# A megakernel of a recurrent layer and a quantized feed-forward: own tiles only rounded at first, the recurrence and the gate moved back

## What was changed

While the own tiles come in they are only rounded and turned for the first product; their layer-normed rows are kept in SBUF (xno) and are transposed at n = 32 to 39, the other tiles at n = 41 to 55. 24 groups instead of 16 stand beside the own tiles, from three column blocks, with four sign buffers. The own tiles' mean and variance come from VectorE's statistics instruction instead of two ScalarE passes. The first 16 blocks of w1 are not summed when they first come; they are read again from n = 65 on, and ScalarE takes their absolute values with an accumulated sum. The projection moves to n = 56 to 59 and the recurrence to n = 61 to 124. The product of a head's result with C moves from GpSimd to VectorE. The gate's 16 chunks come after the last group, with two pairs of PSUM banks in turn, while the bias b1 and the first row tile are loaded. A number of SBUF tiles move for this.

```diff
 
 
 
-    EARLY = [[], [(0, 0), (0, 1)], [(0, 2)], [(0, 3), (1, 0)], [(0, 4), (1, 1), (1, 2)],
-             [(0, 5), (1, 3), (1, 4)], [(0, 6), (1, 5), (1, 6)], [(0, 7), (1, 7)]]
-    GROUPS = [g for tile in EARLY for g in tile] + [(ib, t) for ib in range(2, 16) for t in range(8)]
+    EARLY = [[(0, 0)], [(0, 1)], [(1, 0), (1, 1), (0, 2)], [(1, 2), (0, 3), (1, 3)],
+             [(2, 0), (2, 1), (0, 4), (1, 4)], [(2, 2), (2, 3), (0, 5), (1, 5)],
+             [(2, 4), (2, 5), (0, 6), (1, 6)], [(2, 6), (0, 7), (1, 7), (2, 7)]]
+    NE = sum(len(tile) for tile in EARLY)
+    GROUPS = [g for tile in EARLY for g in tile] + [(ib, t) for ib in range(3, 16) for t in range(8)]
     BLOCK_END = [max(n for n, g in enumerate(GROUPS) if g[0] == ib) + 1 for ib in range(16)]
...
+    def sign_of(n):
+
+        return 4 * (n // 8 + 1) + (n % 8) // 2 if n % 2 == 0 and n // 8 < 15 else None
+
+    def resum_of(n):
+
+        return (n - 65) // 4 if n >= 65 and n % 4 == 1 else None
+
+    def own_turn(n):
+        return n - 32 if 32 <= n < 40 else None
+
+    def other_factors_of(n):
+
+        if n in (32, 36):
+            return 8 + (n - 32) // 4
+        return 10 + (n - 44) // 2 if 44 <= n < 56 and n % 2 == 0 else None
+
+    def other_turn(n):
+        return 8 + (n - 41) // 2 if 41 <= n < 56 and n % 2 else None
+
+    def turn_of(n):
+        return own_turn(n) if own_turn(n) is not None else other_turn(n)
 
     def proj_step(n):
-        return n - 33 if 33 <= n < 37 else None
+        return n - 56 if 56 <= n < 60 else None
+
+    U0 = 61
 
     def unit_of(n):
 
-        return n - 38 if 38 <= n < 38 + 64 else None
-
-    def gate_of(n):
-        return n - 107 if 107 <= n < 123 else None
+        return n - U0 if U0 <= n < U0 + 64 else None
+
+    def weigh_of(n):
+        return (n - U0 - 4) // 2 if n >= U0 + 4 and (n - U0) % 2 == 0 else None
+
+    def ysum_of(n):
+        return (n - U0 - 6) // 2 if n >= U0 + 6 and (n - U0) % 2 == 0 else None
...
+
+    ORDER1 = [(q, True, False) for q in range(16)]
+    for n in range(NE, 128):
+        if sign_of(n) is not None:
+            ORDER1.append((sign_of(n), True, True))
+        if resum_of(n) is not None:
+            ORDER1.append((resum_of(n), False, False))
...
         xnT_ow = sb("xnT_ow", 70 * KB, 16 * TOWN, BF16)
 
+        xo = [sb(f"xo{i}", (166 + 8 * i) * KB, D, F32) for i in range(3)]
+        xno = [sb(f"xno{L}", (134 + 4 * L) * KB, D, BF16) for L in range(8)]
...
+        def gate_banks(c):
+            return pm[:, 3072:4096] if c % 2 else pm[:, 0:1024]
+
+        def spread_banks(c):
+            return pm[:, 2048:3072] if c % 2 else pm[:, 1024:2048]
...
-            for q in range(64):
-                if q >= 3:
-                    e.wait_ge(sgn1, q - 2)
-                    e.wait_ge(abs1, q - 2)
-                e.dma_start(out=w1f[q % 3][:], in_=w1_hbm[q]).then_inc(w1_in[q % 3], 16)
-
-            e.wait_ge(pg_done, 16)
-            e.wait_ge(sf_done, 16)
+            for i, (q, sign, summed) in enumerate(ORDER1):
+                if i < 2:
+                    e.dma_start(out=xo[i][:], in_=x_hbm[TOWN + i * 128:TOWN + (i + 1) * 128, :]).then_inc(xh_in[i], 16)
+                if i == 3:
+                    e.dma_start(out=xo[2][:], in_=x_hbm[TOWN + 256:TOWN + 384, :]).then_inc(xh_in[2], 16)
+                if i >= 3:
+                    e.wait_ge(sgn1, SIGNS1[i - 3])
+                    if SUMS1[i - 3]:
+                        e.wait_ge(abs1, SUMS1[i - 3])
+                    if RESUMS1[i - 3]:
+                        e.wait_ge(resum1, RESUMS1[i - 3])
+                e.dma_start(out=w1f[i % 3][:], in_=w1_hbm[q]).then_inc(w1_in[i % 3], 16)
+
+            e.wait_ge(f1_done, 128)
+            for i in range(4):
+                e.wait_ge(s1_out[i], 16 * 32)
...
-            e.wait_ge(abs1, 64)
+            e.wait_ge(abs1, 48)
+            e.wait_ge(resum1, 16)
             for t in range(8):
                 for c in range(4):
-                    if t == 0:
...
+            def resum(q):
+                i = REPLACE1[q]
+                e.wait_ge(*w1_ready(i))
+                e.activation(out=w1f[i % 3][:], in_=w1f[i % 3][:], func=AF.Abs,
+                             accum_out=aw1[:, q:q + 1]).then_inc(resum1, 1)
 
...
             for L in range(8):
-                if L < 4:
-                    sign1(2 * L)
-                    sign1(2 * L + 1)
+                if L < 7:
+                    sign1(3 + 2 * L)
+                    if L < 6:
+                        sign1(4 + 2 * L)
                 normed(L)
-                if L < 7:
-                    own_sums(L + 1)
-                evict_xn(L)
...
+            for n in range(NE, 128):
+                L, p, r = other_factors_of(n), proj_step(n), unit_of(n)
+                if n == NE:
                     e.wait_ge(const_in, 16 * 6)
                 if L is not None:
                     normed(L)
-                    if L >= 9:
-                        evict_xn(L - 1)
-                if n == 32:
-                    evict_xn(15)
                 if p is not None:
                     project(p)
                 if r is not None:
                     unit(r)
-                if c is not None:
-                    e.wait_ge(pg_done, c + 1)
-                    if c >= 1:
-                        e.wait_ge(yf_done, c)
-                    e.activation(out=gt[:], in_=pm[:, 3072:4096], func=AF.Sigmoid, bias=bgc[:, c:c + 1]).then_inc(gt_done, 1)
-                if n % 2 == 0 and n // 8 < 15:
-                    sign1(4 * (n // 8 + 1) + (n % 8) // 2)
+                if sign_of(n) is not None:
+                    sign1(sign_of(n))
+                if resum_of(n) is not None:
+                    resum(resum_of(n))
+                if turn_of(n) is not None:
+                    evict_xn(turn_of(n))
                 evict1(n)
+
+
+            for c in range(16):
...
+            def moments(L):
+
                 o = 24 * (L % 2)
-                e.wait_ge(x_in[L % 2], 16 * (L // 2 + 1))
-                e.reduce_max(out=ls[:, o + 2:o + 3], in_=xt[L % 2][:], axis=AX.X).then_inc(mm_done, 1)
-                e.tensor_reduce(out=ls[:, o + 3:o + 4], in_=xt[L % 2][:], axis=AX.X, op=ALU.min).then_inc(mm_done, 1)
-
-
-            extremes(0)
+                e.wait_ge(*xl_ready(L))
+                for j in range(4):
+                    e.bn_stats(out=bnb[:, 6 * j:6 * j + 6], in_=x_tile(L)[:, j * 512:(j + 1) * 512]).then_inc(bn_done, 1)
...
+            def weigh(h):
+
+                e.wait_ge(sc_done, 2 * h + 2)
+                if h == 0:
+                    e.wait_ge(C_set, 2)
+                d = d_t[(2 * h + 1) % 6]
+                e.tensor_mul(d[:], d[:], Cfm[:]).then_inc(yp_done, 1)
+
...
             def gate(c):
                 e.wait_ge(wg_in[c % 3], 16 * (c // 3 + 1))
                 if c == 0:
+                    e.wait_ge(ev1_dve, 64)
+                    e.wait_ge(ev1_act, 64)
+                elif c == 1:
                     e.wait_ge(ylo_set, 1)
...
                 else:
-                    e.wait_ge(gt_done, c)
+                    e.wait_ge(gt_done, c - 1)
                 for k in range(16):
                     for tc in range(2):
-                        m = e.matmul(bank(6 + tc), WgB[c % 3][:, k * 128:(k + 1) * 128],
+                        m = e.matmul(gate_banks(c)[:, tc * 512:(tc + 1) * 512], WgB[c % 3][:, k * 128:(k + 1) * 128],
                                      xnT_ow[:, k * TOWN + tc * 512:k * TOWN + (tc + 1) * 512],
                                      start=(k == 0), stop=(k == 15))
                 m.then_inc(pg_done, 1)
...
+                if c == 0:
+                    e.wait_ge(ylo_set, 1)
+                elif c == 1:
+                    e.wait_ge(dm_done, 64)
+                else:
+                    e.wait_ge(sf_done, c - 1)
                 for tc in range(2):
-                    m = e.matmul(bank(4 + tc), selst[:64, c * 128:(c + 1) * 128], yhl[:64, tc * 512:(tc + 1) * 512],
...
-                    turn(8 + (n - 17) // 2)
+            for n in range(NE, 128):
+                p, r = proj_step(n), unit_of(n)
+                if turn_of(n) is not None:
+                    turn(turn_of(n))
...
                     project(p)
                 if r is not None:
                     spread(r)
-                if 44 <= n < 44 + 64 and n % 2 == 0:
-                    y_sum((n - 44) // 2)
...
-                if c is not None:
-                    gate(c)
+                if ysum_of(n) is not None:
+                    y_sum(ysum_of(n))
                 group1(n)
-                if n == 125:
-                    e.wait_ge(sf_done, 16)
-                    e.wait_ge(al_v, 1)
-                    e.wait_ge(ones_set, 1)
-                    e.matmul(bank(4)[:, 0:1], onesf[:], alphas[:, 82:83], start=True, stop=True).then_inc(al_p, 1)
+            y_sum(31)
+            for c in range(16):
...
-                if L + 2 < 16:
```

(190 more changed lines are left out.)

143 lines of the change are left out of this document (39 added, 104 removed).

## The program it belongs to

```python
x = L0_attn_x                                # (4, 2048, 2048)
xn = layernorm(x)
# recurrent branch
p = xn @ Wx;  B, C, bias = p[:128], p[128:256], p[256:288]    # of the last axis
gate  = sigmoid(xn @ Wg + bg)
delta = softplus(bias[..., :, None] + B[..., None, :])        # (b, l, 32, 128)
h_t   = exp(delta_t * A) * h_{t-1} + delta_t ** 2             # along the sequence
y     = einsum('blhn,bln->blh', hs, C)[..., None] + xg * Dp
s     = (y * gate) @ Wo
# feed-forward branch: int8-rounded rows times the signs of the weights
def bit_linear(x, w, b):
    x_n = rms_norm(x);  scale = 127 / max|x_n|
    return (round(x_n * scale) / scale) @ (sign(w) * mean|w|).T + b
g = silu(bit_linear(gelu(bit_linear(xn, w1, b1)), w2, b2))    # w1 8192x2048, w2 2048x8192
out = x + s * g
```

## Where the time went without the edit

| | before |
|---|---|
| median of 3 runs | 1730.41 us (1724.95 to 1733.17) |
| the profiled execution: time | 1722.07 us |
| the profiled execution: span of the slowest core | 1720.5 us |
| spans of the 8 cores | 1705.7 to 1720.5 us |
| mean granted TensorE clock, slowest core | 0.899 |
| TensorE matmuls busy | 1370.3 us (80%) |
| VectorE busy | 1021.0 us (59%) |
| ScalarE busy | 850.0 us (49%) |
| GpSimd busy | 173.0 us (10%) |

### One profiled run, no edit

The page is one execution under the profiler, slowest core; times in us unless marked ns, Lnnn a source line. Parts: engine busy times, 40 slices in busy tenths (PEclk is TensorE's granted clock), DMA queues, the critical chain, the costliest instruction groups (busy, mean ns, idle before and its releaser), DMA issues.

```text
span 1720.5 us, 18947 instructions; the slowest of 8 cores (1705.7 to 1720.5 us)
## 1 busy us (share of the span) xinstructions
PE 1370.3 (80%) x6466; PEld 612.5 (36%) x6466; DVE 1021.0 (59%) x862; ACT 850.0 (49%) x736; POOL 173.0 (10%) x157
## 2 busy tenths in 40 slices
PE   0577689999999999999986677123999999999920
PEld 0333344333333333444433244122444444444410
DVE  5964562699999997333225578878633324333335
ACT  5753452688888884222115468878323233233211
POOL 0010110022222222000000000000001000010134
PEclk9788899999999999999988888555999999999965
DMA  6633963443344446573296745234845345454699
GB/s 198 228 102 116 271 233 116 135 147 147 147 147 147 147 147 195 120 150 74 62 256 149 203 146 188 98 113 158 294 155 210 147 147 199 164 200 145 186 265 286
DMA packets 92206, 289.78 MB, mean 168 GB/s; under 512 B 9040, under 2 KB 17360, under 8 KB 73232
## 3 DMA queue, kind: packets, MB, share of 16 engines
q1 hardware_dynamic: 48576, 196.17, 34.3%
q0 software_dynamic: 15088, 41.95, 10.7%
q10 hardware_dynamic: 28448, 50.46, 7.9%
HBM read 250.00 MB, written 56.62 MB: 178 GB/s over the span
## 4 chain that ended last, share of the span: by engine, by line
PE 57%; DMA 14%; DVE 11%; issue 11%; ACT 5%; ACTq 1%; SPq 0%; DVEq 0%; POOL 0%; POOLq 0%
PE pm L949 23%; PE pm L794 15%; PE pm L877 6%; DMA row<-S1sc 4%; PE pm L920 3%; PE pm L864 2%; DVE d L639 2%; DVE d L647 2%; DMA zb<-S2sc 2%; PE pm L842 2%; DMA out<-zb 2%; DMA xt<-x_sh 2%; DMA ssc<-sev 1%; PE pm L854 1%; DMA sin<-ssc 1%
## 5 line engine op out<-in xcount | busy, mean ns | idle before, releaser
L794 PE MATMUL pm<-sl,k1T 128*128 128x512 bf16 x2048 | 479.4, 391 | 30.6 <-ACT k1T L357 24.9
L949 PE MATMUL pm<-sg,k2T 128*128 128x512 bf16 x2048 | 442.2, 379 | 1.8 <-ACT k2T L464 1.8
L794 PEld LDWEIGHTS pm<-sl,k1T 128*128 128x128 bf16 x2048 | 196.7, 100 | 314.3 <-issue 107.7
L949 PEld LDWEIGHTS pm<-sg,k2T 128*128 128x128 bf16 x2048 | 200.3, 98 | 243.3 <-issue 1.9
L739 DVE TENSOR_REDUCE aw<-w2f 128x1 f32<-128x2048 f32 x64 | 145.5, 2284 | 194.7 <-DMA w2f<-w2blk 194.6
L474 ACT ACTIVATE sg<-w2f 128x2048 bf16<-128x2048 f32 x62 | 118.4, 1910 | 268.0 <-PE pm L949 259.8
L935 PE MATMUL pm<-eyeb_t,k2c 128*128 128x128 bf16 x512 | 54.7, 285 | 127.1 <-DVE k2c L733 98.6
L507 DVE TENSOR_REDUCE aw<-w1f 128x1 f32<-128x2048 f32 x64 | 144.9, 2267 | 5.2 <-DMA w1f<-w1blk 5.2
L920 PE MATMUL pm<-WoB,yfB 128*128 128x512 bf16 x512 | 121.0, 401 | 25.5 <-ACT sev L417 18.6
L298 ACT ACTIVATE sl<-w1f 128x2048 bf16<-128x2048 f32 x64 | 120.8, 1898 | 4.9 <-ACT ev L312 2.6
L877 PE MATMUL pm<-xnT_ow,WgB 128*128 128x512 bf16 x512 | 113.1, 379 | 0.0
(11 more groups left out here) (109 smaller groups left out, 1274.8 us busy)
## 6 DMA issues: line engine op xcount, KB each, us to landing
w1f<-w1blk SPq DMA_DIRECT2D x64, 1024.0 KB, 5.0
w2f<-w2blk SPq DMA_DIRECT2D x64, 1024.0 KB, 4.8
S1sc<-ev ACTq DMA_DIRECT2D x128, 256.0 KB, 2.3
row<-S1sc SPq DMA_DIRECT2D x32, 1024.0 KB, 7.5
xt<-x_sh POOLq DMA_DIRECT2D x16, 1024.0 KB, 6.8
WgB<-Wg POOLq DMA_DIRECT2D x16, 512.0 KB, 5.2
WoB<-Wo POOLq DMA_DIRECT2D x4, 2048.0 KB, 24.9
ssc<-sev ACTq DMA_DIRECT2D x32, 256.0 KB, 4.9
```

The lines of the kernel that those rows point to most:

```text
L794: m = e.matmul(bank(n % 4), k1T[:, k * TOWN + t * 128:k * TOWN + (t + 1) * 128], sl[ib % 2][:, k * 512:(k + 1) * 512], start=(k == 0), sto ...
L949: m = e.matmul(bank(t), k2T[t][:, ic * 128:(ic + 1) * 128], sg2[q % 6][:, c * 512:(c + 1) * 512], start=(ic == 0), stop=(ic == 63))
```

## Forecast, written ahead of the run

The path to the end was taken to run through the first row tile: projection 309 us, first unit 370, recurrence end 716, gate end 841, 60 earlier than 901, less 8. From 1730 that gave 1678 us, range 1650 to 1708.

## On the chip

Run time went down by 3.2%.

The changed kernel takes 1674.32 us (median of 4 runs, 1673.35 to 1676.56), the kernel before 1731.79 us beside it. The ratio is 0.9683, with a 95% interval of 0.9651 to 0.9714: 3.2% faster. The profiled execution took 1676.56 us, its slowest core 1674.7 us (before 1722.07 and 1720.5). The two profiled executions lie 46 us apart, the medians 57 us, because the profiled one of before was quicker than its median by 10 us and that of after slower by 2; what follows accounts for the 46.

What follows compares the result with a forecast made beforehand.

Steps and rivals of the forecast that it cites:

- The start of the projection: Projection was to start near 309 us, not 264: 24 more groups cost 85 us, of which 40 fill waits.
- 61 us: From the projection's start to the recurrence's first unit: the same 61 us as before, so first unit near 370 us.
- The pace of the recurrence: VectorE paces: two units stay at 10.81 us, 64 take 346; ended contention (1.22 us) pays for the moved multiplication (about 1.2).
- The gate: After the last groups: 16 chunks at 6.91 us plus about 0.45 for spreading, 118 us, ending at 841 us.
- fuller DMA: Behind the gate's end: 8 us taken back from the 60 us gain for a fuller DMA.
- the row tile's gain: First row tile, about 901 us before: 60 us earlier, less 8 taken back; all behind it stays as it is.
- The strongest way to the other side: Scan stays slow (38 us), none of the 24 groups fills a wait (40 us): about 1756 us; chance of slower 0.06.

## Review

### Why the prediction was right

The forecast was 1678 us, 52 us less than the 1730 it set out from; measured were 1674 us, 57 us less than the 1732 beside it. Between the two profiled executions, from which all the moments below are read, the difference is 46 us.

**The main cause.** The first row tile of the second half is ready 40 to 49 us earlier (its first quarter is scaled at 845.1 us instead of 885.1, its last at 852 instead of 900.9), and all behind it keeps its length: from there to the second product's start 302 us in both, then 518 against 520 us. That moment comes earlier for two reasons, each confirmed by taking it away. First, 24 groups of the first product stand beside the own tiles, and the eight beyond the former 16 cost nothing there: with 16 groups there, as before, the changed kernel took 1702.8 us, 28 us more, and the projection (the product by Wx, which the recurrence needs) started 27.9 us later. VectorE keeps up in that stage because the first 16 sums of w1 have left it: with these sums put back the kernel took 1697.7 us, and the last own tile came 26.6 us later. Second, the 8 MB of the bias and the first row tile are loaded while the gate runs: with these loads put behind the gate it took 1694.3 us, 20 us more, with 37.0 us of load in the open. The three differences, 28, 23 and 20 us, add up to more than the whole 57; the first two act on the same stage. Other parts of the change were not taken back one by one. One of them is a rival for a share of the first reason: the layer-normed rows of the own tiles, for which TensorE waited three times, 17.9 us, between the own tiles of the kernel before, are turned later now. But the changed kernel has four waits there for the rounded rows instead, 16.8 us, so this alone would explain little; what it is worth was not measured.

**The start of the projection** was forecast at 309 us and came at 304. The term said that of 85 us of groups newly placed ahead of it, 40 would fill waits of TensorE; on balance 45 did. That the size came so close is luck, since it was a guess; the reason was right: from 45 to 135 us TensorE is busy 73.3 us instead of 62.6, and the groups run at a granted clock of 0.89 and 0.96 instead of 0.76 and 0.89. That second part was not in the sum. The sum then let 61 us pass from there to the first unit of the recurrence, as "the same" as before; no row shows 61. It took 52.8 us in the kernel before and 52.8 in the changed one, so this term was 8 us too long.

**The other tiles** were not priced by themselves. From 240 to 296 us the chain of waits goes in a ring for each of them, not over TensorE; in the changed kernel:

```profile
251.74 0.52 POOL ls L1029
252.26 7.44 DMA xt<-x_sh
259.79 2.48 DVE bnb L591 x4
262.32 0.05 issue
262.44 0.28 DVE ls L595
...
263.18 0.52 POOL ls L1029
263.70 6.65 DMA xt<-x_sh
```

GpSimd issues the next tile's load only behind the power (its step in the row's 1/sqrt of the variance) of the tile before, so load, statistics and power follow one another, in 11.4 us for this tile. A load issued a tile earlier was not tried.

**The pace of the recurrence** was forecast unchanged at 10.81 us per two units and came out at 10.61, but the reason given missed half of the change. The forecast said: VectorE's scan is slow (3.56 us) because of GpSimd's multiplication, so moving the multiplication to VectorE ends that and pays for itself. The contention is real, but the move was not needed to end it. With the multiplication put back on GpSimd the changed kernel took 1670.6 us (1674.3 with it on VectorE), with scans of 2.36 us. The reason is that the recurrence now begins at an odd step, so that GpSimd's multiplication falls beside the reduction of w1. The kernel before, with only its recurrence moved by one step, had scans of 2.28 us, a pace of 10.05 us, and took 1713.8 us, 1% less than before. So the multiplication on VectorE is no gain: it takes 1.20 us per two units of what the shift had freed. With it back on GpSimd two units still took 10.71 us, over ScalarE's steps, which now hold the 16 repeated blocks; that these are what keeps it from 10.05 is argued, not tested. The Trainium skill, page "SBUF — State Buffer", section "Who interferes with whom", says that a VectorE instruction with two SBUF inputs contends with a GpSimd instruction that reads SBUF, and that a reduction never does on this chip. The traces agree: the scan, with two inputs in SBUF, grew from 2.28 to 3.62 us beside GpSimd, the reduction stayed at 2.26 us.

**The gate** was sized too small: 118 us were forecast and 138 us measured. The sum took 6.91 us for a chunk and 0.45 for the spreading of y, as if the weights were always there. Undisturbed chunks followed one another in 7.55 us, which is 3 us of the 20. The rest are two waits for weights, 5.14 and 7.22 us, and the two chunks behind them, in 9.92 and 8.55 us instead of 7.08, with a granted clock of 0.71 and 0.81 (1.00 between them):

```profile
732.04 9.92 PE L932 MATMUL pm<-xnT_ow,WgB 128*128 128x512 bf16 x32 [5.14 <-DMA WgB<-Wg]
...
772.35 8.55 PE L932 MATMUL pm<-xnT_ow,WgB 128*128 128x512 bf16 x32 [7.22 <-DMA WgB<-Wg]
```

A chunk's load took 10.3 us (median) instead of 5.1 before; with the loads of the bias and the row tile behind the gate it took 6.3, so most of it is theirs. With these loads moved behind the gate its last chunk starts 12.1 us earlier. So hiding 37 us of loads costs 12 us and is still worth 20.

**The errors cancelled, which is luck.** At the gate's start the kernel was 19 us ahead of the forecast (704 against 723 us): 5 from the projection's start, 8 from the 61 that were 53, 5 from the recurrence, 348 us instead of 353 with the groups behind it. The gate gave 20 us back, so that its end, 842 us, was forecast within a microsecond. A further 8 us were set aside for a fuller DMA behind it. The last quarter was scaled 10 us after the gate's end, but not for DMA: the loads had landed, and the scale and the four scalings follow one another on VectorE:

```profile
845.05 9.14 DVE L752 SCALAR_TENSOR_TENSOR row<-row,a1col,b1B_t 128x2048 f32<-128x2048 f32 x4 [0.24 <-DVE a1col L743]
```

So that term was right in size for a wrong reason. In these traces the row tile's gain is 49 us where 52 were forecast.

**The strongest way to the other side**, 1756 us, had two conditions: the scan stays slow, and no early group fills a wait. Neither came about, though the new step number would have avoided the first without the move.

### What to carry to other kernels

Work that fills an engine's waits is free while the engines that feed that stage have room: here 8 extra groups were free with 36 us of VectorE's sums deferred; with all 24 groups kept and the sums back in the stage the kernel lost 23 us, and the deferral of the sums alone, taken from the kernel before, gave 5 us. Before moving work off an engine because a neighbour slows down beside it, look at the two timelines: the pair may only have to be placed beside another instruction, and a shift by one step of the plan gave 1% with no work moved. When loads are hidden under a stage that streams its own weights, price that stage with its weights arriving late.

### What the runs showed of the hardware

- GpSimd's multiplication of two 128x1024 f32 tiles in SBUF takes 2.37 us beside the scan and 2.36 us beside the reduction; it is VectorE's scan that takes 3.62 us instead of 2.28, when it starts 0.89 us after GpSimd. The growth of 1.34 us is near the 1.48 us that GpSimd still works. The scan with a column as its start value (2.34 us) did not meet it in the timelines read.
- With 16 groups beside the own tiles instead of 24 the granted clock was 0.79 from 45 to 135 us, with TensorE busy 56.0 us in those 90, against 0.89 and 0.96 with 73.3 us busy; the last own tile came 7.5 us later.
- Loads through GpSimd's queue (512 KB, the gate's weights) landed in 5.1 us (median) in the kernel before, 6.3 us when the loads of the bias and the row tile, 8 MB, came after the gate, and 10.3 us beside them.
